# Graph attention with residual and norm: the last two tiles mixed in f32 with the turned probabilities stationary

### What is the reference?

```python
def reference(x, adj, a_0, a_1, a_2, a_3):
    def _edge_scores(h, a_k):
        e = jnp.einsum('bid,bjd->bij', h * a_k[:, 0], h)
        return jax.nn.leaky_relu(e, negative_slope=0.2)
    h = x
    scores = jnp.where(adj == 1, _edge_scores(h, a_0), -9e15)
    ...
    alpha = softmax(scores, axis=-1)
    return layernorm(x + jnp.einsum('bij,bjd->bid', alpha, h), axis=-1)
```

### What was edited?

Tiles 60 and 61 are mixed as pair 0 as before. Tiles 62 and 63 are mixed one by one, in f32: for each of the eight blocks the turned probabilities (128x128) are stationary and x (128 columns) moves, so that the result comes out with rows on partitions and is neither copied nor turned back. Each of the two tiles writes a PSUM bank of its own. The right halves of their turned probabilities are copied whole, as f32, into the free start of `leaky`, and VectorE makes no low part of them. Group 14 is turned back after two blocks of pair 0, the transposes of pair 0 stand in the middle of tile 62, and tile 63 is turned as soon as the high copy of tile 62 is made. VectorE finishes tiles 62 and 63 one after the other.

```diff
--- before.py
+++ after.py
@@ -243,6 +243,8 @@
             return leaky[:, at + c0:at + c1]
 
         last_mixT = masked[:, 0]
+        last_right = leaky[:, 0:N].rearrange("p (k j i) -> p k j i", k=2, j=G)
+        last_out = (S[:, 0, HALF:HALF + P], S[:, 1, HALF:HALF + P])
         out_g = out.rearrange("b (g k p) d -> (b g) p k d", k=G, p=P)
         adj_p = adj.rearrange("b (q k p) n -> (b q) p k n", k=2, p=P)
         x_b = x.rearrange("b (t p) d -> b p t d", p=P)
@@ -570,7 +572,10 @@
                     pe.wait_ge(u_lo_ready, 2)
                 if t >= 1:
 
-                    pe.wait_ge(probsT_lo_ready if half else probsT_ready, t)
+                    if half and t == T - 1:
+                        pe.wait_ge(probsT_hi_ready, t)
+                    else:
+                        pe.wait_ge(probsT_lo_ready if half else probsT_ready, t)
                 for k in range(G):
                     j = half * G + k
                     mm = nc.tensor.transpose(turned[:, half, k * P:(k + 1) * P],
@@ -610,25 +615,36 @@
                 nc.tensor.matmul(to, x_high, lo, start=False, stop=False)
                 return nc.tensor.matmul(to, x_high, hi, start=False, stop=last)
 
-            def mix_pair(pair, blocks):
+            def mix_pair(blocks):
 
                 for j in blocks:
                     if j == 0:
-                        pe.wait_ge(probsT_ready, G * LAST_G + 2 * pair + 2)
+                        pe.wait_ge(probsT_ready, G * LAST_G + 2)
                     if j == G:
-                        pe.wait_ge(probsT_lo_ready, G * LAST_G + 2 * pair + 2)
-                    mm = mix_into(S[:, 0, pair * HALF:pair * HALF + PAIR], LAST_G, j,
-                                  slice(pair * PAIR, (pair + 1) * PAIR), last=(j == TB - 1))
+                        pe.wait_ge(probsT_lo_ready, G * LAST_G + 2)
+                    mm = mix_into(S[:, 0, 0:PAIR], LAST_G, j, slice(0, PAIR), last=(j == TB - 1))
                 if j == TB - 1:
                     mm.then_inc(last_mixed, 1)
 
-            def back_pair(pair):
-
-                pe.wait_ge(last_mixT_ready, pair + 1)
+            def back_pair():
+
+                pe.wait_ge(last_mixT_ready, 1)
                 for k in range(2):
-                    mm = nc.tensor.transpose(S[:, 1, pair * HALF + k * P:pair * HALF + (k + 1) * P],
-                                             last_mixT[:, (2 * pair + k) * P:(2 * pair + k + 1) * P], ident[:])
+                    mm = nc.tensor.transpose(S[:, 1, k * P:(k + 1) * P], last_mixT[:, k * P:(k + 1) * P], ident[:])
                 mm.then_inc(last_back_ready, 1)
+
+            def mix_tile(k, blocks):
+
+                for j in blocks:
+                    if j == 0:
+                        pe.wait_ge(probsT_ready, G * LAST_G + k + 1)
+                    if j == G:
+                        pe.wait_ge(probsT_hi_ready, G * LAST_G + k + 1)
+                    shares = probsT[:, LAST_G % 2, j, k * P:(k + 1) * P] if j < G else last_right[:, k - 2, j - G]
+                    mm = nc.tensor.matmul(last_out[k - 2], shares, x_sb[:, LAST_G // 2 % XS, j],
+                                          start=(j == 0), stop=(j == TB - 1))
+                if j == TB - 1:
+                    mm.then_inc(last_back_ready, 1)
 
             def back(g):
                 pe.wait_ge(mixT_ready, g + 1)
@@ -671,13 +687,13 @@
                     turn(s - TURN, 1)
 
             steps(step)
-            mix_pair(0, range(TB))
+            mix_pair(range(2))
             back(LAST_G - 1)
-            mix_pair(1, range(G))
-            back_pair(0)
-            mix_pair(1, range(G, TB))
-            back_pair(1)
-
+            mix_pair(range(2, TB))
+            mix_tile(2, range(G))
+            back_pair()
+            mix_tile(2, range(G, TB))
+            mix_tile(3, range(TB))
 
             pe.wait_ge(odd_ready, 1)
             nc.tensor.matmul(aux[0:1, 0:1], odd_rows[:], ones[:], start=True, stop=True).then_inc(counted, 1)
@@ -766,7 +782,8 @@
 
                     act.wait_ge(mix_step, G * (g - 1))
                 to, done = ((probsT, probsT_ready), (probsT_hi, probsT_hi_ready))[half]
-                nc.scalar.copy(to[:, g % 2, :, k * P:(k + 1) * P],
+                whole = half and t >= T - 2
+                nc.scalar.copy(last_right[:, t - (T - 2)] if whole else to[:, g % 2, :, k * P:(k + 1) * P],
                                turned[:, half].rearrange("p (j i) -> p j i", j=G)).then_inc(done, 1)
 
             def copy_mix(g):
@@ -776,12 +793,11 @@
                     act.wait_ge(back_ready, g)
                 nc.scalar.copy(mixT[:], mix[:]).then_inc(mixT_ready, 1)
 
-            def copy_pair(pair):
-                act.wait_ge(last_mixed, pair + 1)
+            def copy_pair():
+                act.wait_ge(last_mixed, 1)
 
                 act.wait_ge(probs_ready, T - 1)
-                nc.scalar.copy(last_mixT[:, pair * PAIR:(pair + 1) * PAIR], S[:, 0, pair * HALF:pair * HALF + PAIR]) \
-                    .then_inc(last_mixT_ready, 1)
+                nc.scalar.copy(last_mixT[:, 0:PAIR], S[:, 0, 0:PAIR]).then_inc(last_mixT_ready, 1)
 
             act.wait_ge(a_loaded, 16)
             act.wait_ge(xT_ready, 1)
@@ -811,8 +827,7 @@
                     copy_turned(s - TURN, 1)
 
             steps(step)
-            copy_pair(0)
-            copy_pair(1)
+            copy_pair()
             act.wait_ge(shift_ready, 1)
 
             act.wait_ge(stored[0], 16 * ((LAST_G - 1) // 2) + 16)
@@ -899,8 +914,8 @@
 
                         dve.wait_ge(normed_ready, g - 1)
                 if g == LAST_G:
-                    dve.wait_ge(last_back_ready, k // 2 + 1)
-                    came_back = S[:, 1, k // 2 * HALF + k % 2 * P:k // 2 * HALF + (k % 2 + 1) * P]
+                    dve.wait_ge(last_back_ready, max(k, 1))
+                    came_back = S[:, 1, k * P:(k + 1) * P] if k < 2 else last_out[k - 2]
                 nc.vector.scalar_tensor_tensor(out=y[:, g % 2, k], in0=came_back,
                                                scalar=rinv[:, k:k + 1], in1=x_sb[:, t // TB % XS, t % TB],
                                                op0=ALU.mult, op1=ALU.add).then_inc(y_ready, 1)
@@ -973,7 +988,7 @@
 
                     dve.wait_ge(h_hi_ready, 2 * n + half)
                     low_h(n, half)
-                if 0 <= s - TURN < T:
+                if 0 <= s - TURN < T - 2:
                     split_low_probs(s - TURN)
                 if rest is not None:
                     find_moments(rest)
@@ -1012,7 +1027,8 @@
             dve.wait_ge(last_rstd_ready, 1)
             nc.vector.scalar_tensor_tensor(out=shift[:], in0=moments[:, 0, :, 0], scalar=-1.0, in1=rstd[:, 0],
                                            op0=ALU.mult, op1=ALU.mult).then_inc(shift_ready, 1)
-            finish(range(last + 2, last + G))
+            finish([last + 2])
+            finish([last + 3])
             raise_variance(last + 3, 2)
             norm_pair(0)
             norm_pair(1)
```

### What does the profiler show before the change?

One profiled execution on the slowest core, in us unless ns is written; L12 is line 12 of the kernel. 1 busy time (PEld: TensorE's weight loads), 2 busy tenths in 40 slices (PEclk: granted clock), 3 DMA queues, 4 the chain that ended last, 5 costly groups with the idle time before them and its releaser, 6 DMA issues.

```text
span 264.2 us, 4984 instructions
## 1 busy us (share of the span) xinstructions
PE 252.0 (95%) x1557; PEld 210.4 (80%) x1557; DVE 232.3 (88%) x607; ACT 213.6 (81%) x389; POOL 203.0 (77%) x249
## 2 busy tenths in 40 slices
PE   7969999999999999999999999999999999999980
PEld 6759777888878887888878887887878788887770
DVE  0989979899999899999999899999999989998473
ACT  4598969887997979888897979898897979787621
POOL 5473855839689996889989896889779896949571
PEclk9997999999999999999999999999999999999996
DMA  4989997996798998999899998989999799820112
GB/s 147 339 151 119 276 170 154 93 238 118 132 180 209 171 184 123 154 223 168 176 166 198 158 177 157 171 207 169 185 165 185 80 169 202 98 60 4 41 42 81
DMA packets 30155, 41.23 MB, mean 156 GB/s; under 512 B 1968, under 2 KB 18352, under 8 KB 30128
## 3 DMA queue, kind: packets, MB, share of 16 engines
q0 software_dynamic: 8160, 15.73, 55.0%
q1 hardware_dynamic: 21824, 25.17, 27.4%
q10 hardware_dynamic: 144, 0.00, 0.0%
HBM read 37.75 MB, written 4.19 MB: 159 GB/s over the span
## 4 chain that ended last, share of the span: by engine, by line
PE 90%; ACT 4%; DVE 2%; DMA 1%; issue 1%; POOL 0%; SPq 0%; DVEq 0%
PE turned L576 21%; PE S L552 19%; PE mix L603 9%; PE S L560 9%; PE mix L611 8%; PE mix L609 8%; PE mix L610 8%; PE aux L642 2%; PE aux L513 2%; ACT probs L759 1%; PE S L603 1%; DMA x_sb<-in_x_dram 1%; PE turned L513 1%; ACT probsT L769 1%; ACT leaky L751 0%
## 5 line engine op out<-in xcount | busy, mean ns | idle before, releaser
L576 PE MATMUL turned<-ident,probs 128*128 128x128 f32 x512 | 77.4, 275 | 2.0 <-ACT probsT L769 1.2
L576 PEld LDWEIGHTS turned<-ident,probs 128*128 128x128 f32 x512 | 62.2, 141 | 18.7 <-issue 8.5
L759 ACT ACTIVATE probs<-masked,negmax 128x1024 f32<-128x1024 f32 x64 | 73.2, 1144 | 0.2
L751 ACT ACTIVATE leaky<-S 128x896 f32<-128x896 f32 (+7 forms) x63 | 40.8, 647 | 22.4 <-PE S L560 15.6
L878 DVE CUSTOM_DVE_ANT_0 masked<-leaky,edges,oldmin 128x896 f32<-128x896 f32 (+6 forms) x56 | 55.4, 989 | 1.3
L937 DVE TENSOR_TENSOR probsT_lo<-turned,probsT_hi 128x512 fp32r<-128x512 f32 x64 | 43.9, 686 | 11.2 <-ACT probsT_hi L769 11.1
L852 DVE SCALAR_TENSOR_TENSOR leaky<-S,leaky 128x896 f32<-128x896 f32 (+7 forms) x63 | 45.9, 728 | 6.4 <-ACT leaky L751 6.3
L769 ACT CAST probsT_hi<-turned 128x512 fp32r<-128x512 f32 x64 | 38.5, 601 | 9.9 <-PE turned L576 9.5
L394 POOL TENSOR_TENSOR late_lo<-probsT,late_hi 128x512 fp32r<-128x512 f32 x30 | 42.3, 1412 | 2.5
L866 DVE CUSTOM_DVE_ANT_0 masked<-S,edges 128x128 f32<-128x128 f32 (+6 forms) x56 | 38.1, 680 | 0.0
L769 ACT COPY probsT<-turned 128x512 f32<-128x512 f32 x64 | 37.1, 579 | 0.2 <-PE turned L576 0.2
(11 more groups left out here) (96 smaller groups left out, 480.3 us busy)
## 6 DMA issues: line engine op xcount, KB each, us to landing
edges<-in_adj_dram POOLq DMA_DIRECT2D x30, 512.0 KB, 8.3
edges<-no_edges SPq DMA_DIRECT2D x28, 512.0 KB, 4.8
out_dram<-normed SPq DMA_DIRECT2D x15, 256.0 KB, 3.9
x_sb<-in_x_dram SPq DMA_DIRECT2D x7, 512.0 KB, 5.9
adj_sb<-in_adj_dram SPq DMA_DIRECT2D x2, 512.0 KB, 7.4
adj_sb<-in_adj_dram SPq DMA_DIRECT2D x1, 1024.0 KB, 9.7
x_sb<-in_x_dram SPq DMA_DIRECT2D x2, 256.0 KB, 3.3
out_dram<-normed SPq DMA_DIRECT2D x2, 128.0 KB, 2.1
```

What stands on the lines that cost most here:

```text
L576: mm = nc.tensor.transpose(turned[:, half, k * P:(k + 1) * P], probs[:, t % 2, j * P:(j + 1) * P], ident[:])
L751: nc.scalar.mul(leaky_cols(J, J * P, N), S[:, t % 2, J * P:N], 1.0 / BIG).then_inc(copied, 1)
L759: nc.scalar.activation(probs[:, t % 2], masked[:, t % 2], ACT.Exp, bias=negmax[:, c:c + 1], scale=-1.0, accum_out=rowsum[:, c:c + 1]).then ...
```

### How long did it take before?

| | |
|---|---|
| time, median of 3 runs | 266.94 us (266.42 to 267.9) |
| the profiled execution's own time | 266.32 us |
| its span | 264.2 us |
| mean granted TensorE clock | 0.984 |
| TensorE matmul busy | 252.0 us (95%) |
| VectorE busy | 232.3 us (88%) |
| ScalarE busy | 213.6 us (81%) |
| GpSimd busy | 203.0 us (77%) |

### What was expected?

The prediction took TensorE to bound the kernel up to the change, then a string of short steps from 256.20 us; 0.5 + 0.2 + 0.35, about 1.0 us less, gave 265.9 us, range 265.1 to 267.1.

### What happened to the run time?

New time over old: 0.9947, so faster.

The changed kernel takes 265.38 us (264.87 to 266.21) against 266.84 us (266.09 to 268.38), 19 runs each; the ratio is 0.9947 with a 95% interval of 0.9933 to 0.996, so it is faster by 0.5% (1.1 to 1.8 us). The profiled execution took 264.92 us with a span of 263.0 us. In both kernels the times fall into two groups about 0.7 us apart, and the median of the kernel before lies in the upper group and that of the changed kernel in the lower one; from lower to lower group (266.33 to 265.11 us) and from upper to upper (266.94 to 265.75 us) the change brought 1.2 us.

What follows compares the result with a forecast made beforehand.

Steps and rivals of the forecast that it cites:

- TensorE's work for tiles 62 and 63: At the kernel's end, 4.1 us of passes, matmuls, copy and transposes give way to 3.6 us; last y 0.5 us earlier.
- The way to a slower end: In the 32 new f32 passes, loads hide badly at 190 ns a pass: 6.1 us, time 268.4 us; chance of slower 0.12.
- Tile 63's turning without the wait for VectorE: TensorE no longer waits for VectorE's low half before turning tile 63: 0.40 us of idle loads, about 0.2 on the chain.
- From the last y to the add: VectorE's y to rstd, 1.25 us for a pair, takes about 0.9 for a lone tile, 0.35 us less.
- Tile 62 fits ahead: Tile 62 ends 1.8 us earlier on TensorE, so its finishing fits ahead of tile 63's; no separate gain in the sum.
- Group 14's earlier return: Group 14 comes back some 2 us earlier, so its norm and store, otherwise ending nearly as late, move along; no separate gain.

### Why the kernel became 0.5% faster, and where the prediction was right or wrong

The main cause: tiles 62 and 63 are mixed straight into the layout that VectorE needs, without the copy and the two transposes, and tile 63 is turned without a wait for VectorE. So the last tile's y starts 0.64 us earlier, and with tile 62's y already done the way from there to the add of epsilon is 0.32 us shorter; that is 0.97 us in all, measured at the end of the kernel. It comes through because group 14 reaches VectorE earlier and VectorE makes no low part of tile 63, which stood ahead of work that GpSimd waited for. The forecast was 265.9 us, about 1.0 us less; measured were 265.38 us against 266.84, a ratio of 0.9947 (0.9933 to 0.996).

- **TensorE's work for tiles 62 and 63 (0.5 us forecast, 0.45 measured): right.** The forecast traded 3.2 us of matmuls, a copy of 0.4 and transposes of 0.45 us for 32 f32 passes of 128 columns at 3.6 us. They took 0.89 + 2.69 = 3.58 us, and from the last group's first matmul to the last y it took 7.46 us instead of 7.91. TensorE's matmuls became dearer by 0.4 us; the copy and the two transposes between it and VectorE were worth more.
- **The way to a slower end, weight loads that don't hide behind 128 columns (268.4 us): did not come.** Loads show 192 ns, but the passes follow each other every 112 ns (3.58 us / 32). The Trainium skill (TensorE: Matmul & The Clock Gate, section LDWEIGHTS) has a formula by which a load of 128 columns takes about 107 ns, an estimate. By that estimate load and pass would be nearly level here; the pace of 112 ns in this trace agrees, the recorded 192 ns of a load do not.
- **Tile 63's turning without the wait for VectorE (0.2 us): right.** With that wait put back and tile 62's low part kept, the end took 0.19 us longer.
- **From the last y to the add (0.35 us forecast, 0.32 measured): right.** I expected a lone tile to halve y, statistics and moments but not their latencies. Nearly all of it is the y. With both tiles finished together, stage by stage, this piece took 0.99 us instead of 0.93, while the kernel before needed 1.25. So finishing the two one after the other is worth only 0.06 us, and the other 0.26 are tile 62's y, which now runs in time in which VectorE would otherwise wait, because TensorE delivers that tile 16 passes (1.8 us) ahead of tile 63.
- **"Tile 62 fits ahead" (VectorE finishes it before tile 63's product comes): true, but it rests on a step that the prediction left out.** On VectorE's queue the low part of tile 63, which waits for ScalarE's copy, stood ahead of the last moments of group 13; GpSimd's norm of group 13 hung on these, and y of tile 60 on that norm. With both low parts kept in the changed kernel, the end took 16.49 us instead of 15.65: 0.84 of the 0.97 us were gone, and y of tile 60 started 11.39 us into the stretch measured (from the turning of tiles 61 and 62 on) instead of 10.14. With the same two low parts made but tile 63's set behind those moments, it took 15.83. The prediction priced VectorE's freed work at nothing. The change removed this knot by leaving the low part out; its 0.69 us of work did not matter, its place did. The Trainium skill (TensorE: Matmul & The Clock Gate, section "Architectural detail: the array is 16× 32×32, not 1× 128×128") calls the queues of ScalarE and VectorE strict FIFO (first in, first out). The trace agrees: with the low parts kept, VectorE sat for 2.28 us until 250.37 waiting for the copy, although group 13's remaining statistics and moments needed nothing from it.
- **Group 14's earlier return: right that it matters, wrong in why.** The prediction argued that otherwise group 14's norm and store would end nearly as late as the kernel, and gave the move no price. What matters is VectorE's queue: with the changed kernel's group 14 turned back late, VectorE had 5.6 us of work ahead of it from 254.97 to the last add at 260.59 and did not wait for TensorE in it; the end took 16.57 us, 0.92 more than the changed kernel. The earlier return alone, in the kernel before, brought nothing (16.64 against 16.62 us).

So the parts are not to be added up, and the forecast sum of 1.0 us met the 0.97 of the end partly by luck, since it left two conditions without a price. Undoing either group 14's place or the freeing of VectorE's queue takes back nearly the whole gain at the end of the kernel, as each leaves a second path about as long as TensorE's old one (16.57 and 16.49 us against 16.62).

The end explains 0.97 us of the 1.1 to 1.8 that the interval of the times allows. A second part lies outside the span of the core's instructions: the time of an execution was 2.07 to 2.16 us longer than its span in all 54 executions of the kernel before for which both are known, and 1.75 to 1.92 us in the 19 of the changed kernel, on average 0.26 us less. The chip is not the reason: the kernel that finishes tiles 62 and 63 together had 1.80 to 1.92 us on a chip where the kernel before had 2.07 to 2.16. The two make 1.23 us, and 1.2 us is what each of the two groups of times fell by, the lower and the upper; the medians differ by 1.46 us because that of the kernel before lies in its upper group and that of the changed kernel in its lower one. The forecast had no term for the part outside the span, and why it shrank stays open. It also separates the other kernels: with group 14 turned back late it was 1.79 us, 0.33 less than before, which is most of the 0.50 us by which that kernel's median still lies below the one before, and with both low parts kept 2.12 us, as before.

The start of the stretch measured varied by 0.9 us over seven of the eight profiled kernels (243.52 to 244.45) and stood at 246.01 in one, where the second part of x landed only at 5.8 us and the transposes of x waited for it. Nothing that the change touches runs earlier, so this spread is no part of the gain; that it comes from the opening, with its clock and its loads, is argued and not shown.

### What carries over to other kernels?

At the end of a kernel, a dearer matmul that delivers its result in the layout and the portions in which the next engine wants it can beat a cheaper one that needs a copy and transposes. Before counting such a gain, follow the second path, through the other engines' queues: an instruction that waits for a third engine, ahead of work that another engine hangs on, can hold the gain back whole, and moving it behind that work can be enough. Test the parts of such a change in both directions, since one part alone may show nothing and still be needed.

### What did the runs show of the hardware?

An f32 matmul of 128 moving columns with a new 128x128 stationary operand each time ran at 0.112 us a pass (two passes a matmul), about half of the 0.216 us of a pass of 256 columns, so weight loads recorded at 192 ns each cost next to nothing in such a row. On VectorE, four statistics in a row stood for 0.78 us on the chain (with group 14 turned back late) and two for 0.39, 0.2 us each, while a lone one that waits for its own y stood for 0.31. The time of an execution beyond the span of its instructions differed between kernels that differ in a few lines, and steadily so: 2.07 to 2.16 us before, 1.75 to 1.92 us after.
